# Local attention layers: another order of the attention units, with the output projection, norm and up products of the first 256 tokens issued between later units

## The edit

The units come in another order: the fifth unit completes both head groups of the first two token tiles. The output projection of these 256 tokens, the products that fold the norm's shift into the up biases, and the two norm products are issued before the last two units' turns and weighings have been issued; the up products of the first 256 tokens lie among the norm of the second 256. The norm of each half is now written out in this phase, with PSUM places of its own; the turned probabilities have one PSUM bank instead of two, and the outputs of the units share one. The up products work on 256 columns at a time instead of 512, and the three chunks each have a bank. GpSimd instead of ScalarE copies the lower channel half to `ny`. On VectorE the reciprocals of the last unit come behind the residual addition of the first half and the bias additions.

```diff
-UNIT_ORDER = tuple((j, hg) for hg in range(2) for j in range(NT))
+
+UNIT_ORDER = ((0, 0), (1, 0), (2, 0), (0, 1), (1, 1), (3, 0), (2, 1), (3, 1))
+FIRST_HALF_UNITS = 5
...
-        turned_ps, bias_bank, o_ps = bank[4:6], bank[5], bank[6:8]
-        out_ps = [bank[1][:, 0:H], bank[3][:, 0:H]]
-        a_ps, g_ps = bank[0:2], bank[2:4]
+        turned_ps, o_ps = bank[4], halves_of(bank[5])
+        out_ps, cent_ps, var_ps, bias_ps = bank[6][:, 0:H], bank[6][:, H:T], bank[7][:, 0:H], bank[7][:, H:T]
+        g_ps, a_ps, down_ps = bank[0:3], bank[3:6], halves_of(bank[7])
...
+                    def low_rows(p):
+                        pool.wait_ge(attended, 2 * l + p + 1)
+                        nc.gpsimd.tensor_copy(ny[0:LD, H * p:H * p + H], c.resid[0:LD, H * p:H * p + H]).then_inc(ny_low, 1)
...
-                    for u in range(1, UNITS):
+                    for u in range(1, UNITS - 1):
                         normalise_probs(u)
-
-                pool.wait_ge(attended, 2 * DEPTH)
-                pool.wait_ge(first_kept, 1)
-                nc.gpsimd.tensor_tensor(c.outer[:], c.outer[:], c.resid[:], ALU.add).then_inc(carried, 1)
+                    low_rows(0)
+                    normalise_probs(UNITS - 1)
+                    if l == DEPTH - 1:
+                        carry(0)
+                    low_rows(1)
+                    if l == DEPTH - 1:
+                        carry(1)
...
+                        else:
+                            pe.wait_ge(p_copied, UNITS * l + u)
                         for slot in range(4):
-                            last = nc.tensor.transpose(turned_ps[u % 2][:, P * slot:P * slot + P], probs[u % 2][:, slot], c.ident)
+                            last = nc.tensor.transpose(turned_ps[:, P * slot:P * slot + P], probs[u % 2][:, slot], c.ident)
...
+                        if u:
+                            pe.wait_ge(o_copied, UNITS * l + u)
...
+                        pe.wait_ge(o_copied, UNITS * l + (UNITS if p else FIRST_HALF_UNITS))
                         for m in range(NT):
-                            if m == NT // 2:
-                                pe.wait_ge(o_copied, UNITS * l + NT + 2 * p + 2)
-                            last = nc.tensor.matmul(out_ps[p], w.o[:, m], ot[:, m, H * p:H * p + H], start=(m == 0), stop=(m == NT - 1))
+                            last = nc.tensor.matmul(out_ps, w.o[:, m], ot[:, m, H * p:H * p + H], start=(m == 0), stop=(m == NT - 1))
                     def shift_biases():
...
-                    def normalise():
-
-                        for p in range(2):
-                            pe.wait_ge(ny_low, 2 * l + p + 1)
-                            pe.wait_ge(ny_high, 2 * l + p + 1)
-                            nc.tensor.matmul(norm.cent_ps[p], c.centre, ny[:, H * p:H * p + H], start=True, stop=True).then_inc(norm.cent, 1)
-                        for p in range(2):
-                            pe.wait_ge(norm.squared, 2 * (NORM_LOCAL + l) + p + 1)
-                            nc.tensor.matmul(norm.var_ps[p], c.ones, norm.sq[p], start=True, stop=True).then_inc(norm.var, 1)
-
-                    def up_chunk(ch):
+                    def centre(p):
+                        pe.wait_ge(ny_low, 2 * l + p + 1)
+                        pe.wait_ge(ny_high, 2 * l + p + 1)
+                        nc.tensor.matmul(cent_ps, c.centre, ny[:, H * p:H * p + H], start=True, stop=True).then_inc(centred, 1)
+
+                    def variance(p):
+                        pe.wait_ge(cent_squared, 2 * l + p + 1)
+                        if p == 0:
+                            pe.wait_ge(biases, 2 * l + 2)
+                        nc.tensor.matmul(var_ps, c.ones, norm.sq[p], start=True, stop=True).then_inc(var_ready, 1)
+
+                    def up_chunk(p, ch):
                         at, rows = HC[ch]
-                        if ch >= 2:
-                            pe.wait_ge(gated, CHUNKS * l + ch - 1)
-                        nc.tensor.matmul(g_ps[ch % 2][0:rows, :], w.w1[:, HID + at:HID + at + rows], h2[:], start=True, stop=True).then_inc(up, 1)
-                        nc.tensor.matmul(a_ps[ch % 2][0:rows, :], w.w1[:, at:at + rows], h2[:], start=True, stop=True).then_inc(up, 1)
+                        if ch == 0:
+                            pe.wait_ge(scaled_ready, 2 * l + p + 1)
+                        nc.tensor.matmul(g_ps[ch][0:rows, H * p:H * p + H], w.w1[:, HID + at:HID + at + rows], h2[:, H * p:H * p + H],
+                                         start=True, stop=True).then_inc(up, 1)
+                        nc.tensor.matmul(a_ps[ch][0:rows, H * p:H * p + H], w.w1[:, at:at + rows], h2[:, H * p:H * p + H],
+                                         start=True, stop=True).then_inc(up, 1)
...
-                    for u in range(UNITS - 1):
-                        if u + 2 < UNITS:
-                            scores(u + 2)
+                    for u in range(UNITS - 2):
+                        scores(u + 2)
                         turn(u)
                         if u:
                             weigh(u - 1)
-                    turn(UNITS - 1)
-                    weigh(UNITS - 2)
                     project_out(0)
-                    weigh(UNITS - 1)
+                    shift_biases()
+                    turn(6)
+                    weigh(5)
+                    centre(0)
+                    variance(0)
+                    turn(7)
+                    weigh(6)
+                    weigh(7)
                     project_out(1)
-                    shift_biases()
-                    normalise()
-                    pe.wait_ge(scaled_ready, 2 * l + 2)
-                    up_chunk(0)
-                    up_chunk(1)
-                    down_chunk(0)
-                    up_chunk(2)
-                    down_chunk(1)
-                    down_chunk(2)
-                pe.sem_inc(norm.y, 2 * DEPTH)
+                    up_chunk(0, 0)
+                    centre(1)
+                    up_chunk(0, 1)
+                    variance(1)
+                    up_chunk(0, 2)
+                    for ch in range(CHUNKS):
+                        up_chunk(1, ch)
+                    for ch in range(CHUNKS):
+                        down_chunk(ch)
...
                     for p in range(2):
-                        act.wait_ge(attended, 2 * l + p + 1)
-                        nc.scalar.activation(ny[0:LD, H * p:H * p + H], resid[p][0:LD, :], ACT.Copy).then_inc(ny_low, 1)
-                    norm.scalar(act, NORM_LOCAL + l)
+                        at = 2 * l + p + 1
+                        act.wait_ge(centred, at)
+                        nc.scalar.activation(norm.sq[p], cent_ps, ACT.Square).then_inc(cent_squared, 1)
+                        act.wait_ge(var_ready, at)
+                        nc.scalar.activation(norm.rstd[p], var_ps, ACT.Ln, bias=c.eps[:]).then_inc(var_log, 1)
+                        act.wait_ge(var_log, at)
+                        nc.scalar.activation(norm.rstd[p], norm.rstd[p], ACT.Exp, scale=-0.5).then_inc(inverse, 1)
...
-                    for u in range(UNITS):
-                        if u + 2 < UNITS - 1:
+
+                    def attend(p):
+                        dve.wait_ge(projected_out, 2 * l + p + 1)
+                        nc.vector.tensor_tensor(resid[p], resid[p], out_ps, ALU.add).then_inc(attended, 1)
+                        dve.wait_ge(attended, 2 * l + p + 1)
+                        at = max(H * p, 1)
+                        nc.vector.tensor_copy(ny[LD:P, at:H * p + H], c.resid[LD:P, at - 1:H * p + H - 1]).then_inc(ny_high, 1)
+
+                    def scale_centred(p):
+                        dve.wait_ge(inverse, 2 * l + p + 1)
+                        nc.vector.scalar_tensor_tensor(out=scaled[p], in0=cent_ps, scalar=w.vec[:, 4:5], in1=norm.rstd[p],
+                                                       op0=ALU.mult, op1=ALU.mult).then_inc(scaled_ready, 1)
+
+                    for u in range(6):
+                        if u < 5:
                             maxima(u + 2)
-                        if u + 1 < UNITS:
-                            invert(u + 1, 0)
-                            invert(u + 1, 1)
-                        if u + 2 == UNITS - 1:
-                            maxima(u + 2)
+                        invert(u + 1, 0)
+                        invert(u + 1, 1)
+                        if u == 5:
+                            maxima(7)
                         copy_probs(u)
                         if u:
                             copy_o(u - 1)
                     if l == 0:
                         dve.wait_ge(first_kept, 1)
-                    for p in range(2):
-                        if p:
-                            copy_o(UNITS - 1)
-                        dve.wait_ge(projected_out, 2 * l + p + 1)
-                        nc.vector.tensor_tensor(resid[p], resid[p], out_ps[p], ALU.add).then_inc(attended, 1)
```

(78 more changed lines are left out.)

## The program it belongs to

```python
def _layer(x, wqkv, qs, ksc, wo, lg, lb, w1, b1, w2, b2):
    h = shift_token(x)              # second half of the channels one token later
    q, k, v = jnp.split(h @ wqkv, 3, axis=-1)
    ...
    q = l2norm(q) * qs
    k = l2norm(k) * ksc
    q, k = rotary_xpos(q, k)
    o = local_attention(q, k, v)    # windows of 64 tokens, each with the one before it
    x = x + o @ wo
    h = shift_token(x)
    h = (h - mu) / jnp.sqrt(var + 1e-05) * lg + lb
    a, g = jnp.split(h @ w1 + b1, 2, axis=-1)
    x = x + (a * jax.nn.gelu(g, approximate=False)) @ w2 + b2
    return x
...
x = _layernorm(x + _L0_attn_ref(x, ...))
x = _layernorm(x + _L0_ffn_ref(x, ...))     # relative attention, 32 experts
x = _layernorm(x + _L1_attn_ref(x, ...))    # state space
x = _layernorm(x + _L1_ffn_ref(x, ...))     # _layer twice: the local layers
```

## The kernel as it stood

| what | us |
| --- | --- |
| runs, each the slowest core | 413.62, 450.93, 450.94 |
| the profiled execution, its own time | 414.72 |
| its span on the slowest core (core 3) | 412.9 |
| spans of the 8 cores | 408.8 to 412.9 |
| TensorE busy | 356.9 (86%) |
| VectorE busy | 256.8 (62%) |
| ScalarE busy | 220.3 (53%) |
| GpSimd busy | 147.0 (36%) |

### Its profile

The page is one execution under the profiler, slowest core; times in us unless marked ns, Lnnn a source line. Parts: engine busy times, 40 slices in busy tenths (PEclk is TensorE's granted clock), DMA queues, the critical chain, the costliest instruction groups (busy, mean ns, idle before and its releaser), DMA issues. The chain is left out here.

```text
span 412.9 us, 5814 instructions; the slowest of 8 cores (408.8 to 412.9 us)
## 1 busy us (share of the span) xinstructions
PE 356.9 (86%) x2060; PEld 170.5 (41%) x2060; DVE 256.8 (62%) x477; ACT 220.3 (53%) x477; POOL 147.0 (36%) x149
## 2 busy tenths in 40 slices
PE   2987798999999997879995899959977897979885
PEld 1743332243343323434442465723455632346641
DVE  0379877777476433759963699647667326757532
ACT  2463043463565764679884465324786332596254
POOL 4028144445200000048882191115755002854210
PEclk9999899999999999999999999799989988987999
DMA  7644990000000000990000000000120000120000
GB/s 169 159 124 117 275 310 13 1 2 1 2 0 0 2 2 6 288 320 3 0 2 1 1 0 0 2 0 2 44 47 2 2 0 0 25 67 2 2 0 25
DMA packets 8125, 20.81 MB, mean 50 GB/s; under 512 B 1392, under 2 KB 4976, under 8 KB 7316
## 3 DMA queue, kind: packets, MB, share of 16 engines
q1 hardware_dynamic: 8096, 20.44, 17.6%
HBM read 16.37 MB, written 2.88 MB: 47 GB/s over the span
## 5 line engine op out<-in xcount | busy, mean ns | idle before, releaser
L759 ACT ACTIVATE probs<-psum 128x512 f32<-128x512 f32 x64 | 37.6, 596 | 42.1 <-PE psum L580 36.9
L849 DVE TENSOR_REDUCE max_wide<-psum 128x1 f32<-128x512 f32 x64 | 40.9, 684 | 15.0 <-PE psum L563 14.6
L1000 POOL TENSOR_TENSOR hidden_parts<-hidden_gated,hidden_parts 128x512 f16<-128x512 f32 x28 | 34.3, 1246 | 24.5 <-ACT hidden_parts L1072 24.5
L471 POOL TENSOR_TENSOR rot<-turned_halves 128x512 f32<-128x512 f32 x16 | 20.4, 1295 | 36.7 <-DVE turned_halves L841 36.7
L2007 ACT ACTIVATE l_probs<-psum,l_negmax,l_rq 128x128 f32<-128x128 f32 x64 | 28.4, 457 | 9.4 <-DVE l_negmax L2084 5.6
L1150 DVE TENSOR_TENSOR hidden_gated<-hidden,psum 128x512 f32<-128x512 f32 x32 | 21.2, 682 | 8.0 <-PE psum L1019 3.9
L1740 POOL TENSOR_TENSOR l_probs<-l_probs,l_prob_inverse 128x256 f32<-128x256 f32 x32 | 19.0, 612 | 19.5 <-DVE l_prob_inverse L2089 19.5
L477 POOL TENSOR_TENSOR rot_lo<-rot,rot_hi 128x512 f16<-128x512 f32 x16 | 18.3, 1157 | 19.4 <-ACT rot_hi L752 19.4
L578 PE MATMUL psum<-rot_hi,angle_hi 128*128 128x512 f16 x64 | 24.6, 385 | 0.0
L579 PE MATMUL psum<-rot_lo,angle_hi 128*128 128x512 f16 x64 | 24.3, 379 | 0.0
L580 PE MATMUL psum<-rot_hi,angle_lo 128*128 128x512 f16 x64 | 24.3, 379 | 0.0
(11 more groups left out here) (331 smaller groups left out, 864.8 us busy)
## 6 DMA issues: line engine op xcount, KB each, us to landing
l_weights<-in_l_weights SPq DMA_DIRECT2D x2, 2075.5 KB, 19.2
keys<-in_keys SPq DMA_DIRECT2D x1, 2048.0 KB, 14.3
values<-in_values SPq DMA_DIRECT2D x1, 2048.0 KB, 19.6
values<-values SPq DMA_DIRECT2D x14, 128.0 KB, 2.3
l_consts<-in_l_consts SPq DMA_DIRECT2D x1, 1104.0 KB, 9.2
ss_weights<-in_ss_weights SPq DMA_DIRECT2D x1, 812.0 KB
q_slots<-values SPq DMA_DIRECT2D x6, 128.0 KB, 2.3
k_slots<-values SPq DMA_DIRECT2D x6, 128.0 KB, 2.7
```

What stands on the lines that cost most here:

```text
L471: nc.gpsimd.tensor_tensor(rot[:, r], half[:, r // 2, r % 2, 0], half[:, r // 2, r % 2, 1], ALU.add).then_inc(rot_ready, 1)
L759: nc.scalar.activation(probs[(4 * t + j) % 3][:, 2 * pair + rr], score_banks(t, j, pair)[rr], ACT.Exp, scale=SCALE).then_inc(exped, 1)
L849: nc.vector.tensor_reduce(max_wide[:, k, pair, rr, 8:9], rough_banks(u, k)[rr], AX_X, ALU.max).then_inc(maxed, 1)
L1000: nc.gpsimd.tensor_tensor(hg_parts[x % (BEHIND + 1)][:, 1], hg[x % BEHIND][:], hg_parts[x % (BEHIND + 1)][:, 0], ALU.subtract).then_inc(po ...
```

## A guess before measuring

The prediction took TensorE to bound the kernel; about 0.3 us from the second layer and 1.4 from the first made 1.7 us off 413.6, so 412.0 us, range 407.5 to 416.5, with chance 0.86 of staying within 2%.

## On the chip

The kernel now needs 0.52% less time.

The changed kernel takes 412.95 us (median of 9 runs), the kernel before 415.04 us (9 runs): the ratio is 0.9948 with a 95% interval of 0.993 to 0.9966, some 2.1 us faster. The medians contain executions of 450 us and more, in which one die ran much slower with either kernel; the ratio leaves them out.

A forecast was written before the change was run, and what follows sets the result against it.

The forecast's parts named there:

- the kernel is bound by TensorE here, with only the waits to win: Second local layer: TensorE busy 14.47 of 16.40 us in the units, 17.17 of 19.70 us behind them; little idle time to fill.
- the reciprocals behind the residual and bias additions delay the last unit by some 5 us: Second layer: VectorE's last reciprocals run at about 390 instead of 385.5 us, the last turn at 391.3 instead of 386.43.
- the second projection would end 3.7 us late: Second layer: after the late last turn, its copy, weighing and two copies, it ends near 395.9 us instead of 392.16.
- the rest needs 9.5 us instead of 13.5, so that the second layer gains 0.3 us: Second projection's end to last down product: one half's norm and half the up products remain; net gain about 0.3 us.
- narrower up products: Tail behind the second projection: they cost some issue, so the rest takes a bit more than half of the old 13.5 us.
- the first layer gains 1.4 us because its tail was slower before: First layer's tail, slower before than the second's: it may gain 1.4 us.
- the strongest way to the other side: Both tails: last unit's delay and TensorE's idle gaps lower the granted clock, giving 424 us; slower by over 2% had chance 0.05.

## Looking back

### Why the time came out near the forecast, though not by its sum

**The main cause** of the gain is TensorE's granted clock behind the attention units, not the overlap. Before, the stretch from the last exponential to a layer's sum (the tail) was lowered on some cores in each layer: 10 of 16 lasted 22.7 to 24.3 us instead of 21.0. After, all 16 last 21.5 us at the full clock. Averaged over the cores, the old kernel lost 44.74 - (21.01 + 21.05) = 2.68 us there to the lower clock; the change wins that back and pays 0.93 us of its own, 1.75 us net, of a mean span that is 2.36 us shorter. The remaining 0.6 us lie almost wholly in the unit stages, whose clock varies between cores and runs: the units of both layers came to 85.2 to 85.9 us together in the six kernels profiled, and no cause for those 0.6 us is shown. The slowest core of the changed kernel, core 4, has both tails at the full clock; what is lowered on it are its units, 44.51 us at 0.89 and 43.23 us at 0.92.

Three further kernels show the cause. With four useless products put into the old kernel's wait for the norm, and nothing else changed, it takes 0.9963 of its time (0.9932 to 0.9994), close to the changed kernel's 0.9948, and has no fall behind the norm. With the up products of the first 256 tokens moved behind the second half's norm, so that TensorE waits there again, the changed kernel has 15 of 16 tails lowered; with useless products in that wait, none. The mean spans and granted clocks over all cores, averaged over the runs that stand behind the ratios, agree: 410.61 us at 0.960 for the old kernel (18 runs), 408.51 at 0.966 for the old one with useless products (7), 408.16 at 0.970 for the changed one (7).

What came before a fall in the rows: shift products of one column (they fold the norm's shift into the up biases), norm products, and then 1.91 us in which TensorE waited for the norm. All ten lowered tails have a fall behind that wait, which costs 1.7 us. Three of them have another at the wait of 1.5 us for the last unit, which costs 1.5 us more; that is 0.56 of the 2.68 us. The useless products did not touch this earlier fall (2 of 16 tails), and in the four kernels profiled with the new order none of 64 tails has it. The Trainium skill, page "TensorE: Matmul & The Clock Gate", section "Part 1: The HAM clock gate", says that the default state is the throttled one and that activity releases it, and gives 1.2 and 2.4 GHz as its two levels. The trace agrees: a fall cut out alone shows a granted clock of 0.50, and products of no use in the wait kept the full clock, with 23.96 us at most against up to 26.74 us for the same useful work in the first layer.

**That the kernel is bound by TensorE here, with only the waits to win**, was right as far as it went: at the full clock the new tail is 0.46 us longer per layer, and nothing large was won by overlap.

**That the reciprocals behind the residual and bias additions delay the last unit by some 5 us**: the delay was there, the reason was wrong. The last turn (the transposes of the last unit's probabilities) came 5.39 us behind the last exponential, before 0.95. The reciprocals did come late, 3.92 us behind the last exponential, where the forecast had about 4.5. But with the reciprocals moved ahead, in one run, the turn still came 4.92 us behind, and the tail shortened by 0.53 us only. The last turn stands in TensorE's list behind the first projection (2.00 us), the shift products, another turn and weighing, the centring and the variance product, which itself waits for ScalarE; and GpSimd, too, scales the last probabilities only behind a copy for the norm.

**That the second projection would end 3.7 us late** held: it ended 10.48 us behind the last exponential (383.49 to about 393.97), before 6.68 us (385.48 to 392.16), 3.8 us late.

**That the rest needs 9.5 us instead of 13.5, so that the second layer gains 0.3 us**, was the term that missed. From the end of the second projection to the last down product it took 10.06 us (393.97 to 404.03). The 13.5 is 13.40 by the forecast's own rows (392.16 to 405.56). So the layer at full clock lost 0.46 us (21.05 to 21.51) and gained nothing. With one half's norm left, the way from the second projection to the up products behind the norm is nearly as long as with both: 4.61 us (393.97 to 398.58), before 5.14 us (392.16 to 397.30). The forecast blamed narrower up products for an extra cost in issue; the chain shows none, with 0.43 us for a product of 256 columns and 0.86 us for one of 512.

**That the first layer gains 1.4 us because its tail was slower before**: on the core that the forecast read, core 3, it gained 1.24 us (22.71 to 21.47). Over all cores it gained 0.17 us (21.64 to 21.47), and the second layer, put at 0.3, gained 1.59 (23.10 to 21.51). The prediction gave no reason for the slow tail; it was the lower clock, and reading one core hid that the second layer had it on seven of eight.

**That the delay and the gaps could lower the clock to 424 us**, the strongest way to the other side, named the right lever with the wrong sign. The change closed the gap that lowered the clock. Moving the first half's up products out of the second half's norm shows that side of it: 1.0153 of the time before, by 4.94 us of later work and 4.90 us of lower clock in the tails.

So 412.0 us lay near the measured 412.95 by luck in part: the forecast's 1.7 us were taken off 413.6, the measured gain is 2.1 us from 415.04, a gain that was put down to schedule came from the clock, and a cost of 0.5 us per layer was missed.

### What to carry to other kernels

When a core-to-core spread shows up in a profile, cut every core's trace at the same instruction and set the length of each stretch beside its granted clock before counting idle time: here, for one order of the work, tails at the full clock agreed to 0.06 us on all cores, and everything else in them was the clock. A reordering that only overlaps work may be worth most, or only, for the matmuls that it puts into a wait; useless products in the old kernel's wait are a cheap test of it. Before blaming the last releaser of a delayed instruction, read what stands ahead of it in its own engine's list.

### What the runs showed that was not expected

Behind a wait of 1.91 us, with sparse products ahead of it, the clock fell in 10 of 16 tails of the old kernel; in the changed kernel with the first half's up products moved behind the second half's norm, where three waits of 1.14, 0.47 and 1.53 us were read on one core, it fell in 15 of 16. The new order as a whole was worth almost nothing without the clock: with the last unit's reciprocals early and the full clock on both sides the new tail lasts 20.93 to 20.99 us, the old one 21.00 to 21.05. What stays open is why the old tails fell on three cores in the first layer and on seven in the second, and whether the one-column shift products, which the change also moved, play a part in the fall; moving them alone was not tried. With useless products in the wait behind them they led to no fall.
